# Eight-core recurrent scan: when GpSimd zeroes the features, how the weights are split into loads, and filler matmuls in the last four steps

## The diff under test

GpSimd, no longer VectorE, zeroes the padding of the first features (`x_all[32:128]`, first 8 steps). GpSimd's memset of the rest of `x_all` now waits for the last load of weights, and the load of the other features behind it starts that much later. The weights come in six loads, the first of two matrices where it was three. TensorE's waiting products are three of 256 columns, where they were two of 512. In the last four steps, a bf16 product of ones with 256 columns is issued in each of the three places of the path layers; nothing reads its result. The functions that the diff touches do the same otherwise.

```diff
@@ -23,10 +23,10 @@
 
 TILE = 64
 
-WARM_UP, WARM_WAIT = 6, 2
+WARM_UP, WARM_WAIT, WARM_COLS = 6, 3, 256
 STORED_AT = [32, 64, 96, 120, 128]
 
-LOADS = [["fr1_w1", "identity", "pr1_w1"], ["fr1_w2", "pr1_w2"], ["fr2_w1", "pr2_w1"], ["fr2_w2", "pr2_w2"],
+LOADS = [["fr1_w1", "identity"], ["pr1_w1", "fr1_w2"], ["pr1_w2"], ["fr2_w1", "pr2_w1"], ["fr2_w2", "pr2_w2"],
          ["cw1_flat", "cw1_path", "cw2_repeated", "delta_w_rows"]]
 HIDDEN = sum(LOADS, [])
 COLUMNS = ["fr1_b1", "fr1_b2", "fr2_b1", "fr2_b2", "cb1", "cb2", "pr1_b1", "pr1_b2", "pr2_b1", "pr2_b2", "delta_w"]
@@ -39,6 +39,10 @@
 AFTER_1A, AFTER_1B, AFTER_2A, AFTER_2B, AFTER_HEAD, AFTER_OUT = range(6)
 
 FIRST_LAYERS = [("in", 0, 2), ("1a", 0, 2)]
+
+
+
+BUSY_PLACES, BUSY_COLS = (AFTER_1B, AFTER_2B, AFTER_OUT), 256
 
 
 def path_plan():
@@ -133,7 +137,7 @@
          s_kept, s_stored) = (
             sem(n) for n in ("s_warm", "s_in_zeros", "s_x_zeros", "s_in_w", "s_x", "s_x_rest", "s_columns",
                              "s_x_w_T", "s_delta0", "s_first_sigma", "s_kept", "s_stored"))
-        s_first_x_mm, s_first_x = sem("s_first_x_mm"), sem("s_first_x")
+        s_first_x_mm, s_first_x, s_first_zeros = sem("s_first_x_mm"), sem("s_first_x"), sem("s_first_zeros")
         s_loaded = [sem(f"s_loaded{i}") for i in range(len(LOADS))]
         loaded = {n: s for names, s in zip(LOADS, s_loaded) for n in names}
         s_delta_w, s_zeros_T, s_signs, s_signed, s_sized, s_spread, s_x_1a_mm, s_x_1a = (
@@ -183,6 +187,10 @@
 
         @block.gpsimd
         def _(pool):
+            for first, past in ((32, 64), (64, 128)):
+                pool.memset(x_all[first:past, 0:FIRST_X], 0.0).then_inc(s_first_zeros, 1)
+            pool.wait_ge(s_first_zeros, 2)
+            pool.wait_ge(s_loaded[-1], 16)
             pool.memset(x_all[:, FIRST_X:], 0.0).then_inc(s_x_zeros, 1)
 
         @block.scalar
@@ -226,7 +234,6 @@
         def _(dve):
             dve.memset(warm[:, :], 1.0).then_inc(s_warm, 1)
             for first, past in ((32, 64), (64, 128)):
-                dve.memset(x_all[first:past, 0:FIRST_X], 0.0).then_inc(s_in_zeros, 1)
                 dve.memset(in_w[first:past, :], 0.0).then_inc(s_in_zeros, 1)
 
             def path_layer(what):
@@ -361,9 +368,16 @@
                     pe.wait_ge(s_path_read, n - PATH_BANKS + 1)
                 product(ps_path[n % PATH_BANKS][:, 0:steps * ROWS], path_weight[layer], src).then_inc(s_path_mm, 1)
 
+            def keep_busy():
+
+                pe.wait_ge(s_path_read, len(order))
+                pe.matmul(ps_path[0][:, 0:BUSY_COLS], warm[:, 0:HID], warm[:, 0:BUSY_COLS], start=True, stop=True)
+
             def planned(k, place):
                 for what in plan[k, place]:
                     path_layer(what)
+                if k >= STEPS - FIRST_STEPS and place in BUSY_PLACES:
+                    keep_busy()
 
             pe.wait_ge(s_warm, 1)
             for i in range(WARM_UP):
@@ -371,11 +385,12 @@
 
             pe.wait_ge(s_in_w, 16)
             pe.wait_ge(s_x, 16)
-            pe.wait_ge(s_in_zeros, 4)
+            pe.wait_ge(s_in_zeros, 2)
+            pe.wait_ge(s_first_zeros, 2)
             product(first_x_bank, "x", x_of(0, FIRST_STEPS)).then_inc(s_first_x_mm, 1)
             path_layer(("in", 0, 2))
             for _ in range(WARM_WAIT):
-                pe.matmul(banks[1][:, :], warm[:, 0:HID], warm[:, :], start=True, stop=True)
+                pe.matmul(banks[1][:, 0:WARM_COLS], warm[:, 0:HID], warm[:, 0:WARM_COLS], start=True, stop=True)
             pe.wait_ge(loaded["fr1_w1"], 16)
             pe.wait_ge(s_delta_w, DELTA_COLUMNS)
             pe.matmul(x_1a_bank, x_w_T[:, :], weight["fr1_w1"], start=True, stop=False)
```

## The computation

```python
def _tower(x, w_in, b_in, blocks):
    h = _leaky(x @ w_in + b_in)
    for w1, b1, w2, b2 in blocks:
        h = _leaky(_leaky(h @ w1 + b1) @ w2 + b2 + h)
    return h

def step(prev_delta, xk):
    fk, k = xk
    d = jnp.where(k == 0, fk[:, DELTA_IDX], jax.lax.stop_gradient(prev_delta))
    fk = fk.at[:, DELTA_IDX].set(d)
    fe = _tower(fk[:, :N_FLAT], fw_in, fb_in, flat_blocks)      # two blocks
    pe = _tower(fk[:, N_FLAT:], pw_in, pb_in, path_blocks)      # two blocks
    h = _leaky(jnp.concatenate([fe, pe], axis=-1) @ cw1 + cb1)
    delta = jax.nn.sigmoid(h @ cw2 + cb2)[:, 0]
    return (delta, delta)
_, deltas = jax.lax.scan(step, jnp.zeros((batch,), feats.dtype), xs)   # 128 steps
```

## The kernel as it stood

| what | value |
| --- | --- |
| time, median of 3 runs | 559.65 us (558.99 to 560.53) |
| the profiled execution: time, span of its slowest core | 560.76 us, 559.0 us (core 5) |
| spans of the cores | 555.7 to 559.0 us |
| PE busy, core 5 | 490.5 us (88%) |
| DVE, ACT, POOL busy | 327.0, 198.5, 6.7 us |
| chain that ended last | PE 59%, DVE 17%, ACT 16%, issue 6%, DMA 1% |

### Profiler output for the unedited kernel

The page is one execution under the profiler, slowest core; times in us unless marked ns, Lnnn a source line. Parts: engine busy times, 40 slices in busy tenths (PEclk is TensorE's granted clock), DMA queues, the critical chain, the costliest instruction groups (busy, mean ns, idle before and its releaser), DMA issues.

```text
span 559.0 us, 21403 instructions; the slowest of 8 cores (555.7 to 559.0 us)
## 1 busy us (share of the span) xinstructions
PE 490.5 (88%) x9224; PEld 360.2 (64%) x9224; DVE 327.0 (58%) x1172; ACT 198.5 (36%) x903; POOL 6.7 (1%) x5
## 2 busy tenths in 40 slices
PE   6888888888888888888888888888888888888887
PEld 3766666666666666666666666666666666666665
DVE  5766556556556555556655655655655665665641
ACT  2233333333333333333333333333333333333332
POOL 4000000000000000000000000000000000000000
PEclk8799999999999999999999999999999999999996
DMA  5000000000000000000000000000000000000000
GB/s 101 3 3 2 3 1 2 3 3 2 4 2 2 4 2 2 2 2 2 4 3 2 3 2 3 3 2 1 3 2 4 2 3 2 2 4 1 3 3 1
DMA packets 1377, 2.80 MB, mean 5 GB/s; under 512 B 562, under 2 KB 1106, under 8 KB 1268
## 3 DMA queue, kind: packets, MB, share of 16 engines
q1 hardware_dynamic: 948, 1.36, 1.3%
q10 hardware_dynamic: 336, 0.08, 0.1%
HBM read 1.40 MB, written 0.03 MB: 3 GB/s over the span
## 4 chain that ended last, share of the span: by engine, by line
PE 59%; DVE 17%; ACT 16%; issue 6%; DMA 1%; ACTq 0%; DVEq 0%
PE ps_path L339 13%; PE ps_1b L339 11%; PE ps_1a_2b L339 11%; PE ps_head L339 11%; PE ps_out L339 8%; DVE f_in L277 7%; PE ps_2a L339 6%; ACT l_head L196 5%; ACT sigma L221 5%; ACT l_2a L196 5%; DVE most_in L273 5%; DVE rest_in L274 5%; DMA first_delta<-delta 1%; ACT res L196 0%; DVE minus_ring L260 0%
## 5 line engine op out<-in xcount | busy, mean ns | idle before, releaser
L249 DVE TENSOR_SCALAR p_sum<-ps_path,columns_sb 128x128 f32<-128x128 f32 x128 | 44.8, 350 | 57.9 <-PE ps_path L339 57.9
L273 DVE TENSOR_TENSOR most_in<-sigma,minus_ring 128x64 f32<-128x64 f32 x128 | 28.8, 225 | 64.3 <-ACT sigma L221 64.3
L339 PE MATMUL ps_out<-l_head,sized_w 128*64 128x64 f32 x512 | 43.4, 248 | 26.0 <-ACT l_head L196 25.9
L339 PE MATMUL ps_1a_2b<-sigma,sized_w 128*64 128x64 f32 x512 | 43.3, 248 | 13.7 <-ACT sigma L221 1.3
L339 PEld LDWEIGHTS ps_1a_2b<-sigma,sized_w 128*64 128x64 f32 x512 | 25.9, 136 | 43.7 <-ACT sigma L221 43.6
L339 PEld LDWEIGHTS ps_out<-l_head,sized_w 128*64 128x64 f32 x512 | 25.6, 136 | 43.9 <-ACT l_head L196 43.8
L339 PE MATMUL ps_1a_2b<-l_2a,hidden_w 128*64 128x64 f32 x512 | 43.3, 248 | 11.2
L196 ACT ACTIVATE l_1a<-ps_1a_2b 128x64 f32<-128x64 f32 x128 | 28.7, 224 | 67.6 <-PE ps_1a_2b L339 67.6
L339 PE MATMUL ps_path<-p_mid,hidden_w 128*64 128x128 f32 x512 | 52.0, 280 | 0.5 <-issue 0.4
L339 PE MATMUL ps_1b<-f_in,hidden_w 128*64 128x64 f32 x512 | 43.2, 247 | 7.9
L246 DVE SCALAR_TENSOR_TENSOR p_sum<-ps_path,columns_sb,p_res 128x128 f32<-128x128 f32 x64 | 22.4, 350 | 47.3 <-PE ps_path L339 47.3
(11 more groups left out here) (85 smaller groups left out, 1041.3 us busy)
## 6 DMA issues: line engine op xcount, KB each, us to landing
x_all<-x SPq DMA_DIRECT2D x1, 390.0 KB
hidden_w<-hidden SPq DMA_DIRECT2D x3, 128.0 KB, 6.7
hidden_w<-hidden SPq DMA_DIRECT2D x1, 256.0 KB, 7.4
hidden_w<-hidden SPq DMA_DIRECT2D x1, 192.0 KB, 6.8
x_all<-x SPq DMA_DIRECT2D x1, 64.0 KB, 2.1
out<-delta SPq DMA_DIRECT2D x3, 8.0 KB
in_w<-inputs ACTq DMA_DIRECT2D x1, 32.0 KB, 2.7
first_delta<-delta ACTq DMA_DIRECT2D x1, 32.0 KB, 7.0
```

What stands on the lines that cost most here:

```text
L249: biased = dve.tensor_scalar(total, products, column[path_bias[layer]], None, ALU.add)
L273: dve.tensor_tensor(most_in[:, :], slot(k), ring(minus_ring, k), ALU.max).then_inc(s_most_in, 1)
L339: last = pe.matmul(dst[at:at + TILE, :], w[:, at:at + TILE], src, start=start, stop=True, skip_group_check=True)
```

## On the chip

The kernel needs nearly the same time, 0.29% more.

The changed kernel takes 562.2 us (median of 18, 560.66 to 562.74); beside it the kernel before took 560.46 us (median of 18, 557.72 to 561.55). The ratio is 1.0029 with a 95% interval of 1.0018 to 1.0041: slower, by about 1.6 us. The forecast was 1.8 us faster.

The account below looks back on a forecast made before the run. The slowest core's chain between TensorE and ScalarE sets the end, so only the start and last steps can change. -1.3 - 0.5 = -1.8 us; 559.65 - 1.8 = 557.8 us, range 555.6 to 560.3 us.

Parts of the forecast that it names:

- nothing counted for the memset beside VectorE: First steps: the moved memset, now beside VectorE's work, was named as standing against the gain, with no size given.
- a chance of 0.13 for slower: Whole kernel: probability given to a result slower by over 0.3%, beside 0.52 for faster and 0.35 for within 0.3%.
- a way to about 561.5 us: Strongest contrary case: clock low earlier or longer at the start, memset slowing VectorE, fillers failing; slowest core about 561.5 us.
- the fillers that do not hold the clock: Last steps, condition of the contrary case: the added products fail to keep the granted clock up; no separate size.
- the shorter waiting products: Start, condition of the contrary case: they let the clock fall earlier or stay low longer; no separate size.
- The 0.5 us at the start: Start: a smaller first load and no memset beside it save 0.5 us, an estimate.
- That they hold the clock: Last steps: the fillers keep TensorE busier and were expected to hold the clock on most cores; about -1.3 us on the slowest.
- The size, -1.3 us: Last steps, slowest core: last sigmoid at 556.97 us against 555.64 at full clock, 1.33 us lost, expected back through the fillers.
- work in these places is free: Path layers' places near the end: steps take 4.21 us with or without path layers, so work there costs nothing at full clock.
- VectorE's earlier zeroes freed nothing: Start: zeroes finished earlier on VectorE bring no gain, as transfers end its waits.
- the other features, loaded 8 to 10 us later, came in time: Features loaded some 10 us later are first used in step 3, behind four steps of over 4 us each; no delay.

Follow-up runs that it names:

- the memset early: The changed kernel without the wait of GpSimd's long memset for the last load of weights, all else kept; ratio to the kernel before 0.9990 (0.9978 to 1.0002).

## Afterwards

### Why the prediction was wrong

The prediction was 557.8 us, 1.8 us faster; measured were 562.2 us, about 1.6 us slower (ratio 1.0029, 1.0018 to 1.0041).

**The main cause.** GpSimd's 6.5 us memset of `x_all`, moved behind the weight loads, ran beside VectorE's work of the first step and held up one operation: the `tensor_scalar` that takes the signs of the output weights, 128x128 fp32 from SBUF to SBUF. It took 2.40 to 3.65 us (2.81 on average over the cores) where it had taken 0.22, and ended each time within 0.1 us of the memset's end. The late memset put alone into the kernel before cost 0.59% (0.40 to 0.79%, four executions), where the whole change cost 0.29%. With the whole change in place and only this operation written as a `scalar_tensor_tensor`, it took 0.28 or 0.29 us inside the memset, and the kernel stood at 0.9989 of before (0.9973 to 1.0005). From the start of the first sigmoid input to the fifth sigmoid it then took 28.3 us on average over the cores, against 31.6 us in the changed kernel and 28.4 us before. The Trainium skill, page "SBUF — State Buffer", section "Who interferes with whom", states the rule: GpSimd and VectorE share one pair of SBUF ports under an exclusive lock, which `tensor_scalar` and copies can take in their two-port modes, while two SBUF inputs collide only with a GpSimd instruction that reads SBUF. The runs agree on both sides: 2.81 us against 0.28 us beside the same memset, which reads nothing.

**The second part of the cost.** The hold was on the path, since TensorE's head product waited for the path tower's work behind it in VectorE's order: the first sigmoid came 2.18 us later on average. While TensorE had nothing to do, its clock fell, or stayed at half: on a core that had run at full clock (2.4 GHz) until 14 us, it fell to 1.2 GHz and came back after 24 us. Another 1.02 us was lost in the first steps on average, nearly all of it in the step up to the second sigmoid, which took 5.64 us on the core whose clock came back first and 7.03 and 7.04 us on the two where it came back last. Averaged over all executions, a core of the changed kernel spent 9.7 us at half clock, and 4.3 us with only the sign operation rewritten; at 5.10 us a step at half clock against 4.21 us, these 5.3 us are worth up to 5.3 x 0.89 / 5.10 = 0.9 us, an estimate. No run held the clock with the memset late, so this share of the loss is read from the traces. The two together are 3.20 us at the fifth sigmoid.

**The step that failed: nothing counted for the memset beside VectorE.** The prediction said that the memset would lie beside VectorE's work and counted nothing for it: no term in the sum, and a chance of 0.13 for slower. In place of nothing it cost 3.3 us when it was put alone into the kernel before, and 3.20 us at the fifth sigmoid in the whole change. The prediction named the collision as one of three conditions of a way to about 561.5 us, which lies near the measured time partly by luck. Of the other two, the fillers that do not hold the clock did not come, and the shorter waiting products show no cost: with the sign operation rewritten a core spent 4.3 us at half clock, and 4.4 us with the fillers alone in the kernel before, where the waiting products are the wide ones. The trace of before had it in small: on core 4 the same memset ended at 7.23 us, and an operation of the same kind, the first sigmoid input, began in it:

```profile
0.73 6.50 POOL L186 MEMSET x_all<- 128x7680 f32 x1 [0.29 <-POOLq L456]
...
6.50 0.78 DVE L308 TENSOR_SCALAR sigma<-first_delta,sign,below 128x64 f32<-128x64 f32 x1 [1.43 <-DMA first_delta<-delta]
```

It took 0.78 us there, ending at 7.28, and 0.71 us on core 7, where it began at 6.57; on the other six cores, where it began at 6.99 us or later, it took 0.31 or 0.32 us. Read on the slowest core alone, this could not be seen. With it, the question "which `tensor_scalar` from SBUF to SBUF comes between 10 and 17 us?" has one answer on VectorE, the sign operation at 14.87 us on the slowest core. A memset of 6.5 us that starts once the weights have landed, at about 10 us, would end some 1.6 us later, at about 16.5 us.

**The 0.5 us at the start.** It was a guess that a memset away from the transfers and a smaller first load would bring inputs earlier. The landing of the transfers varies more from core to core than that: the first sigmoid input began between 6.50 and 8.65 us in the profiled execution of before and between 5.88 and 8.27 us in that of the changed kernel, 7.36 and 7.35 us on average. With the sign operation freed, all of the change together came to 0.9989, with an interval that reaches 1, so no such gain is shown.

**The fillers.** That they hold the clock was right: in the profiled execution of before five of eight cores fell to half clock in the last steps, with steps up to 5.10 us, and with the fillers none did. The size, -1.3 us, was wrong in two ways. It was read from one core of an execution that was slower than the others. The slowest core lost 1.33 us in the last steps, core 4 lost 2.97 us and three cores nothing, and the cores of that execution had a mean span of 556.96 us, where 25 others of the same kernel had 555.19 to 556.86 us, 555.97 us on average. Put alone into the kernel before, the fillers took the mean half-clock time of a core from 7.4 to 4.4 us. At 5.10 against 4.21 us a step, 3.0 us less of it are worth about 3.0 x 0.89 / 5.10 = 0.52 us, an estimate. And they were not free: "work in these places is free" was read from the path layers that stood there, but the last four steps took 4.26 or 4.27 us with fillers and 4.21 us with path layers or nothing, 4 x 0.05 = 0.2 us in all. The filler ahead of the head product delays it by 0.06 us, as ScalarE's wait of 0.49 us against 0.43 shows. The remainder, some 0.3 us, is too small to be seen in the time: 0.9999 (0.9989 to 1.0008), an interval of about 0.5 us to either side. Between the two profiled executions the last steps gained 0.77 us on average, against the 1.33 us read from the one core.

**What was right.** VectorE's earlier zeroes freed nothing, since on every core its wait before the first sigmoid input still ended with the transfer, and the other features, loaded 8 to 10 us later, came in time: the stretch from the fifth to the 122nd sigmoid took 492.88 us on average over the cores, and 492.94 us before.

**What stays open.** What the split loads and the narrower waiting products do by themselves was not run; together with all the rest, and the sign operation rewritten, they are within 0.3% of nothing. With it rewritten the step up to the second sigmoid still took 0.28 us more than before (5.84 to 5.93 us), at full clock too; with the memset early it did not (5.62 to 5.69 us). What is late there is not known. Why TensorE's half-clock stretch at the start comes on some cores and not on others stays open too.

### What to carry to other kernels

Before a long GpSimd instruction is moved, list VectorE's operations in the stretch where it will lie, by form: a `tensor_scalar` with SBUF on both sides can be stopped until it ends, and whatever is queued behind it stops too. Splitting the long instruction, placing it where no such operation falls, or giving that operation another form are the ways out, of which only the other form was shown here; moving the memset earlier only changed the victim. Read a loss that varies from core to core on all cores and several executions before counting it as a gain.

### What the runs showed of the hardware

- A VectorE `tensor_scalar` of 128x128 or 128x64 fp32 from SBUF to SBUF ended within 0.1 us of GpSimd's 6.5 us memset wherever it began inside it: 1.84 to 3.65 us in place of 0.22 for the signs, 0.52 to 2.33 us in place of 0.31 for the first sigmoid input. The Trainium skill, page "VectorE: DVE Perf Modes", section "What auto-detection actually checks", gives as the conditions of the two-port mode for fp32 a single source and the destination in SBUF, with outermost dimensions both even or equal; the held operations, 128 or 64 elements a partition, meet them.
- Operations queued behind a held one are shown busy too: with the memset early, three that read PSUM showed 2.06, 1.60 and 1.21 us, to the same end as the held one. Busy time in a profile can so be a wait.
- With no held operation ahead of them, not held inside the memset were operations that read PSUM (`p_sum<-ps_path`, 0.35 us as elsewhere), `scalar_tensor_tensor` on SBUF (0.28 to 0.29 us), and `tensor_scalar` operations of one element per partition (0.13 to 0.21 us in the kernel before, from 3.7 to 5.1 us, with the memset running).
- On core 5 of the changed kernel, at full clock until 14 us, TensorE stood still for 3.5 us from 12.66 us on; the clock fell at about 14.2 us, within that stretch, and stayed at half until about 24.4 us, with TensorE at work again from 16.18 us.
